# Six of eight gather loops issue their indirect DMAs without a bound on the indices

## The edit

The helper's limit becomes optional: without one it passes neither `bounds_check` nor `oob_is_err`. Six callers stop giving the limit (the diff as a whole has six such calls; two of the eight gather loops keep theirs). Their index lists are computed from edge sources or destinations and stay within the table they read.

```diff
                         hold(pool, m["near_done"], e + 1)
                         hold(pool, xd_st[k], i * 16 + 16)
-                        gather_rows(nc, pool, A["x"], near[:, k], xd[:, k], got_x[k], NP_ - 1)
+                        gather_rows(nc, pool, A["x"], near[:, k], xd[:, k], got_x[k])
...
-def gather_rows(nc, pool, source, ids, out, landed, limit):
-
+def gather_rows(nc, pool, source, ids, out, landed, limit=None):
+
+    skip = {} if limit is None else dict(bounds_check=limit, oob_is_err=False)
     for q in range(S):
         nc.gpsimd.indirect_dma_start(
             out=out[:, q], out_offset=None, in_=source,
-            in_offset=bass.IndirectOffsetOnAxis(ap=ids[:, q:q + 1], axis=0),
-            bounds_check=limit, oob_is_err=False).then_inc(landed, 16)
+            in_offset=bass.IndirectOffsetOnAxis(ap=ids[:, q:q + 1], axis=0), **skip).then_inc(landed, 16)
...
-                    gather_rows(nc, pool, D.ext, near[:, r], got[:, r], landed[r], NP_ - 1)
+                    gather_rows(nc, pool, D.ext, near[:, r], got[:, r], landed[r])
...
-                    gather_rows(nc, pool, D.h, near[:, r], got[:, r], landed[r], EP + NP_ - 1)
+                    gather_rows(nc, pool, D.h, near[:, r], got[:, r], landed[r])
...
-                    gather_rows(nc, pool, D.x1, near[:, r], got[:, r], landed[r], EP + NP_ - 1)
+                    gather_rows(nc, pool, D.x1, near[:, r], got[:, r], landed[r])
...
-                    gather_rows(nc, pool, D.x23[0:EP + NP_], near[:, r], got[:, r], landed[r], EP + NP_ - 1)
+                    gather_rows(nc, pool, D.x23[0:EP + NP_], near[:, r], got[:, r], landed[r])
...
-                    gather_rows(nc, pool, D.x23, near[:, r], got[:, r], landed[r], 2 * EP + NP_ - 1)
+                    gather_rows(nc, pool, D.x23, near[:, r], got[:, r], landed[r])
```

## What the kernel has to compute

```python
edge_index = jnp.stack([src, dst])          # src random in 0..99999, dst sorted
h = jnp.maximum(_layernorm(x, axis=-1), 0.0)
x = x + _L0_gnn_ref(h, edge_index, edge_weight, ...)   # Chebyshev propagation twice, then attention
h = jnp.maximum(_layernorm(x, axis=-1), 0.0)
x = x + _L1_gnn_ref(h, edge_attr_32, ..., edge_index)  # gated: x_t[src] * e_t, summed over dst
h = jnp.maximum(_layernorm(x, axis=-1), 0.0)
x = x + _L2_gnn_ref(h, edge_index, ...)                # relu(x[src] @ W + b), summed over dst
h = jnp.maximum(_layernorm(x, axis=-1), 0.0)
x = x + _L3_gnn_ref(h, edge_index, ...)                # [x[dst], x[src] - x[dst]] @ W.T, batch norm, mean over dst
```

## Baseline

| what | value |
|---|---|
| median of three runs | 8283.64 us |
| profiled execution, its own time | 8287.13 us |
| profiled span | 8285.3 us |
| TensorE busy | 4738.2 us (57%) |
| VectorE busy | 4307.6 us (52%) |
| ScalarE busy | 2133.1 us (26%) |
| GpSimd busy | 4010.2 us (48%) |
| gathers of the changed line, all passes | 3,136 issues, 392 for each of eight loops; the six loops of the diff issue 2,352 of them |

### Profiler output for the unedited kernel

How to read it: one execution, slowest core, us unless ns; L and a number is a source line. 1 busy time by engine, 2 the same in 40 slices (tenths; PEclk the granted TensorE clock), 3 DMA queues, 4 the chain that set the end, 5 groups by cost and what they waited for, 6 DMA issues and landing times. The chain is left out here.

```text
span 8285.3 us, 79349 instructions
## 1 busy us (share of the span) xinstructions
PE 4738.2 (57%) x18351; PEld 2365.4 (29%) x18352; DVE 4307.6 (52%) x6926; ACT 2133.1 (26%) x3928; POOL 4010.2 (48%) x3940
## 2 busy tenths in 40 slices
PE   2249956565565556667766546996886343455100
PEld 0014434343343333322211114663332111111000
DVE  1027745455555455544420027775997444788443
ACT  0000034444444322211112212332333111222221
POOL 6650044444444355556656640004664665766566
PEclk5569977777777767755555667777887555777555
DMA  0000022222222233321113322222332333222221
GB/s 12 0 0 17 2 70 86 83 87 88 86 86 90 84 68 74 78 52 48 51 50 76 74 68 78 84 89 53 80 79 79 92 106 95 57 62 58 59 63 52
DMA packets 444563, 541.95 MB, mean 65 GB/s; under 512 B 207491, under 2 KB 221961, under 8 KB 443642
## 3 DMA queue, kind: packets, MB, share of 16 engines
q1 hardware_dynamic: 319050, 449.36, 18.0%
q0 software_dynamic: 125440, 91.77, 6.4%
HBM read 302.04 MB, written 276.42 MB: 70 GB/s over the span
## 5 line engine op out<-in xcount | busy, mean ns | idle before, releaser
L984 POOL DMA_INDIRECT l_got<-d_x,l_near x1176 | 1262.8, 1074 | 1485.2 <-DMA l_near<-d_ls 1015.6
L984 POOL DMA_INDIRECT ln_xd<-in_x,ln_near x392 | 390.7, 997 | 1363.7 <-issue 881.3
L676 PE MATMUL ps<-hot_lo,hot_w 128*128 128x512 bf16 x2351 | 567.8, 406 | 446.8 <-issue 352.2
L984 POOL DMA_INDIRECT p_got<-d_ext,p_near x392 | 399.0, 1018 | 338.1 <-DMA p_near<-in_src_rows 211.2
L618 DVE SCALAR_TENSOR_TENSOR hot_w<-iota_hi,hiS,vals 128x384 bf16<-128x384 bf16 x392 | 242.6, 619 | 595.2 <-remote 363.2
L984 POOL DMA_INDIRECT p_got<-d_tx,p_near x392 | 399.1, 1018 | 272.8 <-issue 229.2
L984 POOL DMA_INDIRECT p_got<-d_h,p_near x392 | 396.6, 1012 | 260.3 <-DMA p_near<-d_ls 130.6
L2159 POOL DMA_INDIRECT out<-fi_res,fi_near x392 | 381.2, 972 | 254.1 <-issue 168.3
L1143 DVE TENSOR_TENSOR_SCAN p_sums<-same,p_sums,ps 65x1024 f32<-65x1024 f32 (+3 forms) x98 | 229.4, 2340 | 477.6 <-remote 253.7
L562 POOL DMA_INDIRECT d_pos<-place,near x392 | 385.9, 984 | 169.8 <-issue 157.0
L676 PEld LDWEIGHTS ps<-hot_lo,hot_w 128*128 128x128 bf16 x2352 | 236.7, 102 | 778.5 <-issue 532.2
(11 more groups left out here) (357 smaller groups left out, 11900.4 us busy)
## 6 DMA issues: line engine op xcount, KB each, us to landing
d_x<-ln_x SPq DMA_DIRECT2D x196, 256.0 KB, 2.2
l_xd<-d_x SPq DMA_DIRECT2D x147, 256.0 KB
d_ext<-ln_ext SPq DMA_DIRECT2D x98, 264.0 KB
ln_x<-in_x SPq DMA_DIRECT2D x98, 256.0 KB
d_h<-ln_hb SPq DMA_DIRECT2D x98, 256.0 KB, 2.2
d_x<-l_x SPq DMA_DIRECT2D x98, 256.0 KB
out<-d_x SPq DMA_DIRECT2D x49, 512.0 KB
l_got<-d_x,l_near POOLq DMA_INDIRECT x1176
```

The lines of the kernel that those rows point to most:

```text
L676: last = nc.tensor.matmul(bank(h), hot_w[:, r, k], hot_lo[:, r, 512 * h:512 * h + 512], start=False, stop=False)
L984: nc.gpsimd.indirect_dma_start(out=out[:, q], out_offset=None, in_=source, in_offset=bass.IndirectOffsetOnAxis(ap=ids[:, q:q + 1], axis=0) ...
```

## Forecast, written ahead of the run

Gather issue on GpSimd was taken to limit chiefly the attention-source and relu passes, not the node pass. About 50 us there plus 10 in the other edge passes: 8283.6 - 60 = about 8224 us, range 8075 to 8296 us.

## On the chip

The edit cost 1.2% of the run time.

The changed kernel is slower. Its median is 8376.88 us (8353.64 to 8388.19, six runs) beside 8279.44 us (8268.14 to 8284.28, six runs) for the kernel before: a ratio of 1.0115 [1.0099, 1.0130], about 97 us. The profiled execution took 8390.83 us.

The account below looks back on a forecast made before the run.

Parts of the forecast that it names:

- The node pass was put at nothing: Pass over the node table: it takes 1810 us, its gathers are busy 391 us, so none of the saving reaches the end.
- GpSimd's handling of the indices: Inside each 997 ns gather: GpSimd's own work on 128 indices can shrink without the bound, by a guessed 0.1 us per gather.
- The 0.30 us between two gathers: Between gather starts 1.30 us apart in a dense run: not the register moves, so dropping those saves nothing by itself.
- The register move: One 29 ns move per gather in GpSimd's queue, running ahead of the gathers; dropping it saves nothing by itself.
- The attention-source and the relu pass: Two edge passes: perhaps two thirds of 392 x 0.1 = 39 us each comes through, about 50 us.
- the other three edge passes: Edge passes with other work beside a similar gather load, such as VectorE's in the gated pass: perhaps 10 us together.
- Two thirds of the saving: Attention-source and relu passes: the share of each pass's 392 x 0.1 = 39 us expected to come through.
- The other side: Gathers cost the same or more, or meet stores, loads and VectorE's operations: about 8305 us; chance 0.11 for slower by over 0.2%.

## Looking back

### Why the prediction was wrong

It forecast 8224 us, 60 us faster, with a range of 8075 to 8296 us; the median is 8376.88 us, slower by 1.15% [0.99, 1.30] and outside the range.

**Main cause.** The gather of `x` rows in the node pass, issued a little faster, makes the signals late by which TensorE lets ScalarE go on, in most of the pass's cycles (a cycle is two node groups, with eight gathers of `x` and eight of `dinv` in a row). With only this call's bound dropped the kernel takes 8361.09 us for 8272.12; with the other five dropped and this one kept, 8262.08. Before, ScalarE is released a median 18.65 us after the cycle's first gather, often while GpSimd still gathers; after the change this is at 22.83 us, when all 16 gathers are over. The short cycles are lost by it: 20 of 44 were released at 17 to 19.6 us and took 35.2 us, after the change one is, and 36 are released after 22.4 us and take 39.5. The mean cycle goes from 36.96 to 39.45 us, which over some 48 cycles is 120 us; the pass's stretch of `x` gathers grows from 1770.7 to 1881.3 us. VectorE waits for ScalarE (798.3 us of idle time ahead of its line L226 after), and GpSimd's next gathers wait for indices from VectorE (894.2 us), so the delay stands on the path. An early release isn't enough, though: in 7 of the 44 cycles, in both kernels, it came at 8.7 to 11.5 us and TensorE's next signal only at 24 us, and these cycles took 39.9 and 39.7 us.

**The node pass was put at nothing.** This is the step that failed. Its reasoning was that gathers busy 391 us in a pass of 1810 us can't set its length, so their speed can't matter. The busy share was read for the whole pass; in each cycle of 37 us GpSimd's run of 16 gathers lasts 20.5 us, mostly without a break, and for part of it TensorE, VectorE and ScalarE all stand still (4 us in one cycle before the change, 8 us in one after it). In the kernel before, ScalarE idled 607.9 us ahead of its write of `ln_hf` for a releaser the profile doesn't find, and this group of the page wasn't followed up. Gathers which are off the path by their busy time still decide when TensorE's signals come through: in one cycle of the changed kernel the signals of three groups of matmuls came within 0.22 us of each other, 16.4 us after the recorded end of the first. A pause of some 2.3 us between the two eights of a run shows by how much: all three signals come in it, the release comes at 11.6 us, the cycle takes 28.4 us, and the kernel 7868.45 us, 4.9% [4.5, 5.4] less than the kernel before. With the pause and all the bounds it takes 7862.65 us, so the diff's loss is then gone.

**GpSimd's handling of the indices was to shrink by a guessed 0.1 us per gather.** Right in kind, and about double the measured size: a gather goes from 997 to 945 ns, 0.052 us. The 0.30 us between two gathers stays, as was said. The register move goes with the bound, so its own cost isn't separated from the 0.052 us. That a bound costs time in GpSimd's own handling agrees with the Trainium skill, page "DMA: Bandwidth & Descriptors", section "SWDGE vs HWDGE vs iDMA", by which a GpSimd core computes the descriptors of such a DMA in software.

**The attention-source and the relu pass were to give about 50 us, the other three edge passes 10.** Wrong: together they give nothing that can be told from zero. Five edge loops without bounds save 1,960 x 0.052 = 102 us of GpSimd's time, and the kernel with just these takes 0.9991 [0.9969, 1.0013] of the time before, from 26 us less to 11 more. Two thirds of the saving was to come through in the attention-source pass. There GpSimd's busy time fell by 22.3 us and its idle time rose by 18.7, most of it waiting for index lists (130.6 to 144.5 us), so the pass gained 4.9 us (608.4 to 603.5). The relu pass took 606.4 us from first to last gather for 614.4, which is inside the spread of the other traces (606.3 to 617.2 us without the bound, 611.1 to 638.4 with it). Much of the gathers' idle time in these passes is spent waiting for index lists (1099.6 us in the three last edge passes after, 1015.6 before), so time saved on the gathers can turn into waiting for lists. The gated pass even took longer: from first to last gather 658.2, 646.6 and 642.3 us in the three traces without its bound, 631.3 to 640.5 in the seven with it, the kernel before among them (634.5). Why isn't shown.

**The other side** was named as 8305 us: the gathers cost the same or meet stores, loads and VectorE when issued faster. The direction happened, but not the mechanism: VectorE's busy time in the node pass is 946.85 us before and 945.99 after, so its operations weren't slowed; it stood idle. Whether the traffic of the stores and loads plays a part wasn't tested. The size, over 8305 by 72 us, was not foreseen either, with a chance of 0.11 on this side.

**What is shown and what isn't.** Shown: the one call that causes the loss, the late signals of TensorE, and that an interval without gathers removes both. Not shown: what holds the signals while gathers run, why the first of them sometimes slips through, and why, without a pause, a cycle is mostly short only when it does so at 17 to 19.6 us. Four explanations fell. It isn't that two spacings alternate, since dropping both bounds of the pass takes 8377.08 us, as much. It isn't that the release follows the run's end by a fixed time: the run then ends 0.43 us sooner and the release stays. Neither the shorter pitch nor the form of the instruction is needed: with every bound kept and a wait and a 0.12 us memset behind each `x` gather, inside the 0.30 us that are idle anyway, the pitch stays 1.30 us and the kernel takes 8326.54 us for 8243.86, with the release at 22.73 us. What is left, argued and not shown, is that the kernel before sits in a fine interleaving, in which the first of TensorE's signals gets through during the second eight gathers, and that even small changes on GpSimd in the first eight upset it. The same change on the second eight alone costs little (8292.89 us for 8269.71).

### What to carry to other kernels

An engine's share of busy time in a pass says little about a run of its instructions inside one cycle: see who waits during that run and for what, and take idle time with a releaser the profile can't name as an open cost on the path. Where a long unbroken run of indirect DMAs from GpSimd stands beside a chain through TensorE, try to break the run up at the point where that chain's result is due; here that was worth 5%, where dropping five of the six bounds gave nothing measurable. A matmul's recorded end isn't the time at which a waiting engine may go on: look at when the reader starts. Shortening an instruction pays only in stretches where its engine is limited by its own issue, and not by lists that arrive.

### What the hardware showed that was not expected

- Without a bound an indirect DMA over 128 rows takes 945 ns on GpSimd for 997; the 0.30 us to the next is the same.
- TensorE's signals reach ScalarE late while GpSimd issues a long run of gathers: 22.7 to 22.8 us after the first gather (medians) in the five kernels where most cycles wait for the end of the run, whether the run of 16 ends at 19.7 or at 20.5 us, and 11.6 us with a pause of 2.3 us in the middle. The Trainium skill, page "SBUF — State Buffer", section "Who interferes with whom", has contention only in a port pair that VectorE and GpSimd share, and lets TensorE wait for no one. No run here shows a port at work; the delay of TensorE's signals is measured, and it decides, whatever carries it.
- Many of SyncE's own DMA issues are slower during the gathers, too: 149 of 320 within the runs of the changed kernel's 44 cycles took over 0.6 us, and 19 of 340 between the runs. Its queue's timeline in the changed kernel, first under the gathers, then behind them:

```profile
1967.75 0.66 SPq L825 DMA_DIRECT2D d_xd<-ln_xd  x1
1970.54 0.70 SPq L829 DMA_DIRECT2D d_ext<-ln_ext  x1
1972.69 0.70 SPq L833 DMA_DIRECT2D d_h<-ln_hb  x1
...
1987.80 0.35 SPq L829 DMA_DIRECT2D d_ext<-ln_ext  x1
1988.46 0.36 SPq L833 DMA_DIRECT2D d_h<-ln_hb  x1
```

An issue takes 0.66 to 0.70 us for 0.35, and they stand 2.2 to 2.8 us apart for 0.7. So what is slower while gathers run isn't TensorE's signals alone. Which part of the chip it is stays open.

- The granted TensorE clock is low in the stall: 1.00 (2.4 GHz) in the stretch from 1956 to 1968 us of the changed kernel, where TensorE works, and 0.50 (1.2 GHz) in the 20 us after it, in which it was busy 5.58 us. The windows of the changed kernel:

```profile
1956.00:1968.00 12.00, 9.13 (x54) 6.14 (x52) 7.96 (x18) 4.21 (x11) 8.94 (x10) 1.00 0.20 44
1968.00:1988.00 20.00, 5.58 (x10) 2.59 (x10) 6.72 (x12) 7.69 (x17) 6.64 (x7) 0.50 0.22 78
```

The whole node pass has a mean of 0.77 before, 0.75 after, and 0.86 with the pause; what part of the pause's gain comes from that isn't separated.
